# Separate x2 and y tables, and a stored second product, in a four-layer graph network

## The chip, the cores and the metric

The kernel runs on one core of a Trainium2 chip. The core has TensorE (PE, with its weight loads shown as PEld), VectorE (DVE), ScalarE (ACT), GpSimd (POOL), SyncE (SP) and 16 DMA engines that all queues share. The metric is device microseconds of one execution.

## The reference, cut to what matters

100,000 nodes with 128 features (F) each and 25,000 directed edges pass four residual layers, each of the form x = x + layer(relu(layernorm(x))). The third and fourth are what the change touches:

```
# layer L2: sum over neighbours, then two dense layers with batch norm over all nodes
h = (1 + eps) * h + segment_sum(h[dst], src)
h = relu(batchnorm(h @ w1 + b1))
h = relu(batchnorm(h @ w2 + b2))
x3 = x2 + h
# layer L3: weighted neighbour sum, one dense product
out = x3 + segment_sum(w * (relu(layernorm(x3)) @ W3)[dst], src)
```

In the kernel's names, x2 is the node table after layer two, y is h @ w1 for every node, and the second product (called y2 below) is relu(batchnorm(y)) @ w2.

## The kernel before, in words

Everything is fp32. Tables of all nodes lie in HBM; a stage streams them in groups of 256 nodes (J = 2 rows to a partition) or 512 nodes (J4 = 4 rows to a partition, ND4 = 196 groups). Edges are sorted, padded to tiles of 128, and handled two tiles at a time (NS = 99 steps). Each engine runs its own program; semaphores and step lags set the order. `steps_at(k, r, lag, n)` means: in iteration k, do step k - lag. `drive` interleaves several streams per iteration and unrolls by four, and each engine works through its stream in order.

The stages, in order: tables, sort and dense pass 1 (writes x2 for all nodes, `dense1_*`); three edge stages; `l1_*`, which scatters new x2 rows (L1708); `l2_*` beside dense pass 2 (`dense2_*`: reads x2, writes y); `replace_y_rows`, which scatters y of nodes that have edges (L2003); the batch-norm pass; and the last stage.

Table layout: `xy_d` holds for each node a row of x2 (512 bytes) followed by a row of y (512 bytes). Dense pass 1 writes both halves, the y half as zeros out of `X2Z`. Dense pass 2 reads the x2 halves and writes the y halves in 512-byte pieces. Row numbers used by indirect DMAs are doubled (L1634, L1831, L1833, L1990).

The batch-norm pass (lines 2076 to 2170) computes, for each group of 512 nodes: load y (L2091), four PE transposes into PSUM (L2156), ACT relu with the first batch norm folded into scale and bias (L2142), PE matmul with w2 (L2164), and DVE statistics straight from PSUM (L2122). The product is then dropped. Beside it POOL gathers the x2 and y rows of the neighbour of each edge tile (`GXY`, L2107), and SP stores them into `edge_d` (L2096).

The last stage interleaves, per iteration, one edge step with two dense steps. A dense step reads x2 and y of 512 nodes (`XYB`, one 512 KB load, L2188) and computes everything again: four transposes (L2237), relu (L2206), matmul with w2 (L2244), relu with the second batch norm (L2213), four transposes back (L2252), addition of x2 on DVE (L2224), store of x3 into the output (L2193). An edge step does the same for 256 edge rows (L2414, L2358, L2421, L2368, L2441, and DVE additions L2322 and L2323), then layer L3's sums (L2384, L2386) and product (L2433). POOL scatters finished rows over the output (L2455) once the dense groups up to there are written.

On DVE the order of one iteration is: `l3_dve_rows` (with L2322 and L2323 in it), first dense step, `l3_dve_sums`, second dense step. On PE it is: `l3_pe_turn`, first dense step, `l3_pe_sums` (which makes what L2322 reads), second dense step. In PSUM the dense part of this stage has three single buffers, `bank[0]`, `bank[1]` and `bank[2]`.

Of the kernel before, what the change touches and what calls it, by code (L numbers as in the profile page):

```python
# [103 lines left out]
def gnn_kernel(nc, N, E, d, out):  # L104
# [34 lines left out]
    xy_d = dram("xy_d", [2 * N, F])  # L139
    node_xy = xy_d.rearrange("(n c) f -> n (c f)", c=2)  # L140
    x2_rows, y_rows = node_xy[:, 0:F], node_xy[:, F:2 * F]
# [18 lines left out]
    with top:  # L160
# [353 lines left out]
        zeroed = sig("zeroed")  # L514
# [16 lines left out]
        X2Z = sb("X2Z", [128, 4, J, 2 * F], fp32, edge_mem)  # L531
# [12 lines left out]
        x2_groups = by_group(x2_rows, J)  # L544
        xy_groups = by_group(node_xy, J)
        y_groups = by_group(y_rows, J)
# [5 lines left out]
        def dense1_sp(sp):  # L552
            def emit(k, r):
# [6 lines left out]
                for s, b in steps_at(k, r, 4, ND):  # L560
                    P = rows_in(s)
                    sp.wait_ge(d_x1.sem, d_x1.at(s))
                    sp.sem_inc(sp_fence, 1)
                    if isinstance(s, int) and s == 0:
                        sp.wait_ge(zeroed.sem, 1)
                        sp.sem_inc(sp_fence, 1)
                    sp.dma_start(group(xy_groups, s, NF), X2Z[0:P, b, :, :]).then_inc(x_out.sem(b), 16)
            return emit

        def dense1_dve(dve):  # L570
            if not dense_at[0]:
                dve.memset(X2Z[:, :, :, F:2 * F], 0.0).then_inc(zeroed.sem, 1)

            def emit(k, r):
# [13 lines left out]
                for s, b in steps_at(k, r, 3, ND):  # L588
# [3 lines left out]
                    dve.tensor_tensor(X2Z[0:P, b, :, 0:F], dX[0:P, b, :, :],  # L592
# [3 lines left out]
                    dve.tensor_tensor(X2Z[0:P, b, :, 0:F], X2Z[0:P, b, :, 0:F],  # L596
# [1019 lines left out]
        def l1_dve(dve):  # L1616
            def emit(k, r):
                for s, b in steps_at(k, r, 7, NS):
                    sums_ready(dve, s)
                    dve.wait_ge(fetched2.sem(b), fetched2.at(s, b))  # L1620
                    if begun(s - 4):
# [12 lines left out]
                    dve.tensor_scalar(idx2[:, b, :], by_d.key_s[:, bass.ds(J * s, J)], 2, None, ALU.mult) \  # L1634
                        .then_inc(idx_ready2.sem, 1)
# [57 lines left out]
        def l1_pool(pool):  # L1693
            def emit(k, r):
# [7 lines left out]
                for s, b in steps_at(k, r, 8, NS):  # L1702
# [4 lines left out]
                    for j in range(J):  # L1707
                        pool.indirect_dma_start(  # L1708
                            xy_d, bass.IndirectOffsetOnAxis(ap=idx2[:, b, j:j + 1], axis=0), OUT[:, b, j, :], None,
                            bounds_check=2 * N - 1, oob_is_err=False).then_inc(scattered.sem(b), 16)  # L1710
# [94 lines left out]
        idx_ready.open(2), stored.open(1), stored2.open(1), fetched.open(1), gathered.open(2 * J), ln_made.open(4), rooted.open(1), ln2_made.open(5), rooted2.open(1), h2_made.open(1), turned.open(1)  # L1805
# [6 lines left out]
        def l2_dve(dve):  # L1812
            def emit(k, r):
# [13 lines left out]
                for s, b in steps_at(k, r, 0, NS):  # L1827
                    if begun(s - UNROLL):
                        dve.wait_ge(gathered.sem(b), gathered.at(s - UNROLL, b))
                    dve.sem_inc(dve_fence, 1)  # L1830
                    dve.tensor_scalar(idx[:, b, :], by_s.other[:, bass.ds(J * s, J)], 2, None, ALU.mult) \  # L1831
                        .then_inc(idx_ready.sem, 1)
                    dve.tensor_scalar(idx2[:, b, :], by_s.key_g[:, bass.ds(J * s, J)], 2, None, ALU.mult) \  # L1833
                        .then_inc(idx_ready.sem, 1)
# [23 lines left out]
        def l2_pool(pool):  # L1858
            def emit(k, r):
                for s, b in steps_at(k, r, 1, NS):  # L1860
# [11 lines left out]
                    gather(pool, xy_d, s, b, G)  # L1872
                    for j in range(J):
                        pool.indirect_dma_start(XE[:, b, j, 0:F], None, xy_d,
# [92 lines left out]
        def replace_y_rows(rows_v, buf):  # L1967

            idx_ready.open(1), fetched.open(1), scattered.open(J)
            with nc.Block() as block:  # L1970
# [12 lines left out]
                def _(dve):  # L1983
                    def emit(k, r):
                        for s, b in steps_at(k, r, 0, NS):
                            if begun(s - 4):
# [3 lines left out]
                            dve.tensor_scalar(idx[:, b, :], by_s.key_s[:, bass.ds(J * s, J)], 2, 1, ALU.mult, ALU.add) \  # L1990
                                .then_inc(idx_ready.sem, 1)
# [3 lines left out]
                def _(pool):  # L1995
                    def emit(k, r):
                        for s, b in steps_at(k, r, 0, NS):
# [4 lines left out]
                            for j in range(J):  # L2002
                                pool.indirect_dma_start(  # L2003
                                    xy_d, bass.IndirectOffsetOnAxis(ap=idx[:, b, j:j + 1], axis=0),
                                    buf[:, b, j, :], None, bounds_check=2 * N - 1, oob_is_err=False) \
# [47 lines left out]
        p_s = sig("p_s").open(1)  # L2053
        p_z = sig("p_z").open(1)
        p_b = sig("p_b").open(1)
        p_x = sig("p_x").open(1)
        y4, xy4 = by_group(y_rows, J4), by_group(node_xy, J4)
# [18 lines left out]
        yb = shared(0, 4, b=4, j=J4)  # L2076
        z2 = pair[:, :, :, :].rearrange("p b r w -> p b (r w)")
        GD = UNROLL
        gathered.open(J), stored.open(1)
        with ExitStack() as ph:  # L2080
            GXY = sb("GXY", [128, GD, J, 2 * F], fp32, ph)
            with nc.Block() as block:
                @block.sync
                def _(sp):
                    for n in range(max(ND4, 2 * (NS + 4))):
                        if n < ND4:
                            b, P = n % 4, rows4(n)
                            if n >= 4:
                                sp.wait_ge(p_t.sem, p_t.at(n - 4))
                                sp.sem_inc(sp_fence, 1)  # L2090
                            sp.dma_start(yb[0:P, b], group(y4, n, NF4)).then_inc(y_in.sem(b), 16)  # L2091
                        s = n // 2 - 3
                        if n % 2 and 0 <= s < NS:
                            sp.wait_ge(gathered.sem(s), gathered.at(s, s))
                            sp.sem_inc(sp_fence, 1)
                            sp.dma_start(edge_v[s][:, :, 0:2 * F], GXY[:, s % GD, :, :]).then_inc(stored.sem(s), 16)  # L2096
# [424 lines left out]
```

## Time and profile before

| | us |
|---|---|
| median of 3 runs | 7529.42 (7528.66 to 7542.52) |
| the profiled execution's own time | 7537.8 |
| its span, first to last instruction | 7536.1 |
| tables, sort, dense pass 1 | 0 to 1712 |
| edge stages of layers one and two | 1712 to 4366 |
| `l2_*` beside dense pass 2, then dense pass 2 alone | 4366 to 6062 |
| `replace_y_rows` | 6062 to 6326 |
| batch-norm pass | 6326 to 6660 |
| last stage | 6660 to 7536 |

Over the whole span PE is busy 65%, DVE 69%, ACT 47% and POOL 39%; the DMA engines move 956.79 MB. No engine bounds the kernel throughout, so the time has to be read stage by stage. The stage borders are read from the first and last starts of the lines of each stage.

### The profile page before, as it was taken

What the parts mean: (1) busy time and instruction counts of PE and PEld (TensorE: products, weight loads), DVE (VectorE), ACT (ScalarE), POOL (GpSimd) and SP (SyncE); (2) the same over time, 40 slices, a digit from 0 to 9 for tenths busy, and PEclk for the clock granted to TensorE, in tenths of its full rate; (3) what the DMA queues carried; (4) which work ended last, traced back from release to release, by engine and by line L of the source; (5) the groups of instructions that cost most, each with busy time, mean ns of one, the idle gap of its engine ahead of it and who ended that gap; (6) DMA issues with size and microseconds to landing.
All of it is one profiled execution on the core that took longest, in us unless ns stands there. A gap on an engine that the chain in (4) does not pass through costs nothing. (4 is left out here: it accounts for less than half of the span.)

```text
span 7536.1 us, 152550 instructions
## 1 busy us (share of the span) xinstructions
PE 4926.0 (65%) x22056; PEld 3259.4 (43%) x22056; DVE 5201.3 (69%) x21692; ACT 3559.2 (47%) x8853; POOL 2909.6 (39%) x2985
## 2 busy tenths in 40 slices
PE   6777677762338886776555545555888812988887
PEld 3555344541116665555333324344444401445554
DVE  7888788874546666887888857777888822445555
ACT  2555244542323334554555545555555501455554
POOL 1222167226766662222555544443000066522222
PEclk9999999995559999999555556666555556999999
DMA  1333143334446664444344454444333335998886
GB/s 59 109 109 109 53 94 99 110 99 95 99 94 109 112 112 105 111 110 106 93 96 98 98 82 108 108 109 106 94 93 94 93 93 160 332 301 277 276 275 199
DMA packets 1183866, 956.79 MB, mean 127 GB/s; under 512 B 186423, under 2 KB 1023249, under 8 KB 1183636
## 3 DMA queue, kind: packets, MB, share of 16 engines
q1 hardware_dynamic: 1085556, 816.38, 38.2%
q0 software_dynamic: 98080, 138.27, 8.6%
q14 instruction: 199, 1.63, 0.1%
q8 instruction: 31, 0.51, 0.0%
HBM read 584.14 MB, written 375.80 MB: 127 GB/s over the span
## 5 line engine op out<-in xcount | busy, mean ns | idle before, releaser
L509 ACT ACTIVATE dense_mem<-dense_mem,dnm,drs 128x128 f32<-128x128 f32 x1564 | 686.6, 486 | 532.3 <-DVE dnm L494 532.3
L823 PE MATMUL bank<-M,S 128*128 128x128 f32 (+2 forms) x1584 | 538.9, 437 | 557.6 <-DVE OUT L1176 321.1
L1097 POOL DMA_INDIRECT sorted_d<-row,place_i x392 | 376.8, 961 | 901.3 <-DVE place_i L1065 836.3
L737 PE MATMUL bank<-dense_mem,w 128*128 128x256 f32 (+1 forms) x782 | 469.0, 702 | 378.8 <-DVE dense_mem L677 363.7
L823 PEld LDWEIGHTS bank<-M,S 128*128 128x128 f32 x1584 | 359.7, 274 | 780.1 <-issue 455.4
L504 ACT ACTIVATE drs<-dmv,ln_eps 128x2 f32<-128x2 f32 (+1 forms) x782 | 230.1, 294 | 807.0 <-DVE dmv L482 800.0
L799 POOL DMA_INDIRECT G<-in_x_dram,idx x396 | 373.5, 943 | 574.3 <-DVE XE L1460 455.2
L799 POOL DMA_INDIRECT G<-a_d,idx x396 | 401.8, 1015 | 403.4 <-issue 327.1
L2003 POOL DMA_INDIRECT xy_d<-OUT,idx x198 | 194.7, 983 | 907.5 <-DMA OUT<-edge_d 855.0
L835 ACT ACTIVATE M<-bank 1x128 f32<-1x128 f32 (+2 forms) x788 | 209.2, 265 | 706.4 <-PE bank L823 451.3
L1087 PE MATMUL bank<-hot,ident 128*128 128x512 f16 x776 | 236.0, 386 | 374.0 <-DVE place L1057 374.0
L477 DVE BATCH_NORM_STATS2 dst<-dense_mem 128x6 f32<-128x128 f32 x1564 | 376.3, 282 | 143.1 <-issue 124.7
L2455 POOL DMA_INDIRECT out_dram<-X,key_s_by_src x198 | 196.9, 995 | 677.4 <-DVE X L2288 311.8
L645 PE MATMUL bank<-dense_mem,w1r 128*128 128x256 f32 x1564 | 422.5, 393 | 14.0 <-DVE dense_mem L585 9.7
L636 PE MATMUL bank<-w2lr,dense_mem 128*128 128x128 f32 x3128 | 423.2, 279 | 0.9 <-ACT dense_mem L615 0.8
L737 PEld LDWEIGHTS bank<-dense_mem,w 128*128 128x128 f32 x782 | 192.0, 305 | 525.0 <-DVE dense_mem L677 525.0
L636 PEld LDWEIGHTS bank<-w2lr,dense_mem 128*128 128x128 f32 x3128 | 382.5, 193 | 6.2 <-ACT dense_mem L615 1.5
L1296 ACT ACTIVATE hid<-bank,b 128x256 f32<-128x256 f32 x396 | 166.2, 471 | 398.1 <-PE bank L1257 398.1
L615 ACT ACTIVATE dense_mem<-bank,b 128x256 f32<-128x256 f32 (+1 forms) x782 | 325.4, 466 | 53.1 <-PE bank L645 43.3
L799 POOL DMA_INDIRECT G<-xy_d,idx x198 | 186.7, 943 | 421.5 <-issue 378.4
L721 PE MATMUL bank<-ident,dense_mem 128*128 128x128 f32 (+1 forms) x782 | 250.6, 421 | 140.2 <-ACT dense_mem L509 138.5
L2156 PE MATMUL bank<-ident,dense_mem 128*128 128x128 f32 (+1 forms) x784 | 125.4, 284 | 314.9 <-DMA dense_mem<-xy_d 302.3
(277 smaller groups left out, 14545.8 us busy)
## 6 DMA issues: line engine op xcount, KB each, us to landing
xy_d<-X2Z SPq DMA_DIRECT2D x390, 256.0 KB, 2.2
XYB<-xy_d SPq DMA_DIRECT2D x195, 512.0 KB
KQ<-keys_dst SPq DMA_DIRECT2D x396, 128.0 KB
EDGE<-edge_d SPq DMA_DIRECT2D x99, 512.0 KB
dense_mem<-in_x_dram SPq DMA_DIRECT2D x390, 128.0 KB
dense_mem<-xy_d SPq DMA_DIRECT2D x390, 128.0 KB
xy_d<-dense_mem SPq DMA_DIRECT2D x390, 128.0 KB
dense_mem<-xy_d SPq DMA_DIRECT2D x195, 256.0 KB
```

Of the source, the lines that this page charges most:

```text
L477: last = dve.bn_stats(st[0:P, j, :], X[0:P, j, :])
L504: act.activation(rs[0:P, :], mv[0:P, :, 1], ACT.Sqrt, bias=ln_eps[0:P, :]).then_inc(rooted.sem, 1)
L509: last = act.activation(dest[0:P, j, :], X[0:P, j, :], ACT.Relu, bias=nm[0:P, j:j + 1], scale=rs[0:P, j:j + 1])
L615: act.activation(dhid[:, b % 2, m, 0:J * P], bank[1][:, m * W:m * W + J * P], ACT.Relu, bias=b1[:, m:m + 1]).then_inc(d_hid_sb.sem, 1)
L636: last = pe.matmul(bank[2][0:P, j * F:(j + 1) * F], dhid[:, b % 2, m, j * P:(j + 1) * P], w2lr[:, m, F:2 * F], start=(m == 0), stop=(m == 1))
L645: pe.matmul(bank[1][:, m * W:m * W + J * P], w1r[:, m * 128:(m + 1) * 128], dhT[:, b % 2, 0:J * P], start=True, stop=True).then_inc(d_hid. ...
L721: last = pe.transpose(bank[0][:, j * P:(j + 1) * P], dh[0:P, b % 2, j, :], ident[0:P, 0:P])
L737: pe.matmul(bank[1][:, 0:J * P], w1[:, :], dhT[:, b % 2, 0:J * P], start=True, stop=True) \
L799: pool.indirect_dma_start(buf[:, b, j, :], None, table, bass.IndirectOffsetOnAxis(ap=idx[:, b, j:j + 1], axis=0)) \
L823: pe.matmul(SS4[:, j, 0:width], S[:, b % 2, j, :], M[:, b % 2, j, 0:width], start=True, stop=True) \
L1087: last = pe.matmul(bank[4 + b % 2][:, :], ident16[:, :], hot[:, u, :], start=False, stop=True, skip_group_check=True)
L1097: pool.indirect_dma_start(out_rows, bass.IndirectOffsetOnAxis(ap=place_i[:, b, :], axis=0), row[:, b, :], None) \
```

## The change

`xy_d` is split into `x2_d` and `y_d`. Dense pass 1 writes x2 alone, and the row numbers are no longer doubled. In `l2_*` the gathered neighbour rows of x2 are also stored to `edge_d` there; in the batch-norm pass POOL gathers only y rows. The batch-norm pass gets an ACT copy of the second product from PSUM into SBUF (`y2b`), DVE takes its statistics from that copy, and SP stores it, still transposed, to a new table `y2_d`. The last stage's dense step reads y2 and x2 (two loads of 256 KB): the first four transposes, the first relu and the matmul are gone. Its transposes back alternate between two PSUM banks. On DVE the additions L2322 and L2323 move from `l3_dve_rows` to the end of `l3_dve_sums`.

```diff
-    xy_d = dram("xy_d", [2 * N, F])
+    x2_d = dram("x2_d", [N, F])
+    y_d = dram("y_d", [N, F])
+    y2_d = dram("y2_d", [128 * ND4, 128 * J4])
...
-                    sp.dma_start(group(xy_groups, s, NF), X2Z[0:P, b, :, :]).then_inc(x_out.sem(b), 16)
+                    sp.dma_start(group(x2_groups, s, NF), dOut[0:P, b, :, :]).then_inc(x_out.sem(b), 16)
...
-                dve.memset(X2Z[:, :, :, F:2 * F], 0.0).then_inc(zeroed.sem, 1)
...
-                    dve.tensor_scalar(idx[:, b, :], by_s.other[:, bass.ds(J * s, J)], 2, None, ALU.mult) \
-                        .then_inc(idx_ready.sem, 1)
+                    dve.tensor_copy(idx[:, b, :], by_s.other[:, bass.ds(J * s, J)]).then_inc(idx_ready.sem, 1)
...
                     sp.dma_start(own_v[s][:, :, 0:F], XE[:, b, :, 0:F]).then_inc(stored.sem(b), 16)
+                    sp.dma_start(edge_v[s][:, :, 0:F], G[:, b]).then_inc(stored.sem(b), 16)
...
# batch-norm pass, SP
                         sp.dma_start(yb[0:P, b], group(y4, n, NF4)).then_inc(y_in.sem(b), 16)
+                    m = n - 5
+                    if 0 <= m < ND4:
+                        sp.wait_ge(p_c.sem, p_c.at(m))
+                        sp.sem_inc(sp_fence, 1)
+                        sp.dma_start(y2_v[m][:, 0:J4 * rows4(m)], y2b[:, m % 4, 0:J4 * rows4(m)]) \
+                            .then_inc(y2_out.sem(m), 16)
...
-                            sp.dma_start(edge_v[s][:, :, 0:2 * F], GXY[:, s % GD, :, :]).then_inc(stored.sem(s), 16)
+                        sp.dma_start(edge_v[s][:, :, F:2 * F], G[:, s % UNROLL]).then_inc(stored.sem(s), 16)
# batch-norm pass, ACT
+                    for s, b in steps_at(k, r, 3, ND4):
+                        P = rows4(s)
+                        act.wait_ge(p_y.sem, p_y.at(s))
+                        if begun(s - 4):
+                            act.wait_ge(p_s.sem, p_s.at(s - 4))
+                        if begun(s - 4):
+                            act.wait_ge(y2_out.sem(b), y2_out.at(s - 4, b))
+                        act.activation(y2b[:, b, 0:J4 * P], bank[2 + b % 2][:, 0:J4 * P], ACT.Copy) \
+                            .then_inc(p_c.sem, 1)
# last stage, SP, ACT, DVE, PE
-                    sp.dma_start(XYB[0:P, b, :, :], group(xy4, s, NF4)).then_inc(xy_in.sem(b), 16)
+                        sp.wait_ge(p_z.sem, p_z.at(s - ND8))
+                        sp.sem_inc(sp_fence, 1)
+                    sp.dma_start(Y2B[:, b, 0:J4 * P], y2_v[s][:, 0:J4 * P]).then_inc(y2_in.sem(b), 16)
...
+                    sp.dma_start(X2B[0:P, b, :, :], group(x4_groups, s, NF4)).then_inc(x2_in.sem(b), 16)
...
-                    act.activation(a1[:, b % 2, 0:J4 * P], bank[0][:, 0:J4 * P], ACT.Relu,
-                                   bias=bn[:, 1:2], scale=bn[:, 0:1]).then_inc(p_a.sem, 1)
...
-                    act.activation(z2[:, b % 2, 0:J4 * P], bank[1][:, 0:J4 * P], ACT.Relu,
+                    act.activation(z2[:, b % 2, 0:J4 * P], Y2B[:, b, 0:J4 * P], ACT.Relu,
...
-                        last = pe.transpose(bank[0][:, j * P:(j + 1) * P], XYB[0:P, b, j, F:2 * F], ident[0:P, 0:P])
...
-                    pe.matmul(bank[1][:, 0:J4 * P], w2[:, :], a1[:, b % 2, 0:J4 * P],
-                              start=True, stop=True).then_inc(p_y.sem, 1)
...
-                    if begun(s - 1):
-                        pe.wait_ge(p_x.sem, p_x.at(s - 1))
+                    if begun(s - 2):
+                        pe.wait_ge(p_x.sem, p_x.at(s - 2))
                     for j in range(J4):
-                        last = pe.transpose(bank[2][0:P, j * F:(j + 1) * F], z2[:, b % 2, j * P:(j + 1) * P],
+                        last = pe.transpose(bank[b % 2][0:P, j * F:(j + 1) * F], z2[:, b % 2, j * P:(j + 1) * P],
```

## Rows read from the trace of the kernel before

**Rows 1.** Windows, one row per stage: busy us (instructions), granted clock, DMA share, rate.
```profile
core 0: us, PE busy (x) PEld busy (x) DVE busy (x) ACT busy (x) POOL busy (x), PEclk, DMA share, GB/s
...
4366.00:5250.00 884.00, 473.03 (x1610) 337.46 (x1610) 613.14 (x2927) 500.52 (x1504) 373.86 (x396) 0.62 0.48 105
5250.00:6062.00 812.00, 669.87 (x1727) 348.98 (x1726) 655.91 (x2868) 413.98 (x1150) 0.00 (x0) 0.50 0.32 93
...
6326.00:6660.00 334.00, 278.51 (x1176) 146.46 (x1176) 158.60 (x218) 152.50 (x198) 187.18 (x198) 0.95 1.01 309
6660.00:7536.00 876.00, 732.24 (x4138) 465.75 (x4138) 468.50 (x1687) 497.32 (x887) 196.93 (x198) 0.97 0.82 263
```

**Rows 2.** Waits in the last stage: us in total, times, longest us.
```profile
DVE OUT L2322 <- PE bank L2441: 294.1, 99, 3.9
```

**Rows 3.** Waits in the last stage, PE.
```profile
PE bank L2252 <- DVE ystat_mem L2224: 107.8, 95, 2.4
```

**Rows 4.** Groups by line, last stage, PE: busy us, mean ns, idle before.
```profile
L2244 PE MATMUL bank<-a,w 128*128 128x512 f32 x392 | 201.3, 595 | 0.4 <-ACT pair L2213 0.3
...
L2237 PE MATMUL bank<-ident,XYB 128*128 128x128 f32 (+1 forms) x784 | 118.7, 275 | 14.1 <-DMA XYB<-xy_d 13.1 <-ACT a L2206 1.0
```

**Rows 5.** The line L2322: duration ns, first and last start.
```profile
L2322 DVE TENSOR_TENSOR OUT<-EDGE,bank x99: 420/421/423, 6686.2 to 7507.2; 128x256 f32<-128x256 f32 x99
```

**Rows 6.** Timeline of DVE, first and last work of one iteration.
```profile
7002.51 0.42 DVE L2322 TENSOR_TENSOR OUT<-EDGE,bank 128x256 f32<-128x256 f32 x1 [2.80 <-PE bank L2441]
...
7007.49 0.60 DVE L2315 TENSOR_SCALAR S<-KQ,key_p_by_src,nrm 128x128 f32<-128x128 f32 x2
```

**Rows 7.** Timeline of SP's queue, issues of one iteration.
```profile
7014.59 0.38 SPq L2344 DMA_DIRECT2D EDGE<-edge_d  x1
...
7016.00 0.33 SPq L2188 DMA_DIRECT2D XYB<-xy_d  x1
```

**Rows 8.** Windows: steady batch-norm pass, start of the last stage, steady last stage.
```profile
6380.00:6620.00 240.00, 215.61 (x914) 112.55 (x913) 106.54 (x153) 118.51 (x153) 143.86 (x154) 0.99 1.09 333
6664.00:6668.00 4.00, 1.47 (x6) 1.10 (x7) 0.00 (x0) 0.78 (x1) 0.00 (x0) 0.50 1.01 402
6700.00:7460.00 760.00, 654.40 (x3758) 417.11 (x3758) 423.88 (x1523) 452.64 (x808) 175.15 (x176) 1.00 0.87 277
```

**Rows 9.** DMA in the batch-norm pass: packets and bytes; issues with KB each.
```profile
DMA packets 139570, 103.21 MB, mean 309 GB/s; under 512 B 7882, under 2 KB 133226, under 8 KB 139562
...
dense_mem<-xy_d SPq DMA_DIRECT2D x195, 256.0 KB
edge_d<-GXY SPq DMA_DIRECT2D x99, 256.0 KB
```

**Rows 10.** DMA in the last stage; the last figure is us to landing.
```profile
DMA packets 103808, 230.24 MB, mean 263 GB/s; under 512 B 12612, under 2 KB 25286, under 8 KB 103780
...
out_dram<-ystat_mem SPq DMA_DIRECT2D x195, 256.0 KB, 6.2
```

**Rows 11.** Groups by line, whole span: ACT's relu and a PSUM copy.
```profile
L2142 ACT ACTIVATE a<-bank,bn 128x512 f32<-128x512 f32 x196 | 152.0, 776 | 155.3 <-PE bank L2164 154.0 <-DVE bn L2042 1.3
...
L710 ACT ACTIVATE dense_mem<-bank 128x256 f32<-128x256 f32 x391 | 141.3, 361 | 1.7 <-PE bank L737 1.7
```

**Rows 12.** The tile X2Z: the memset that the change removes.
```profile
L572 DVE MEMSET X2Z<- x1: 912/912/912, 106.4 to 106.4; 128x1024 f32 x1
```

**Rows 13.** Waits of SP's queue, whole span.
```profile
SPq L1887 <- ACT XE L1904: 440.4, 99, 8.1
```

**Rows 14.** Timeline of PE in the batch-norm pass: two steps either side of a clock change.
```profile
6532.80 1.92 PE L2164 MATMUL bank<-a,w 128*128 128x512 f32 x2
...
6535.36 1.91 PE L2164 MATMUL bank<-a,w 128*128 128x512 f32 x2
...
6537.80 1.02 PE L2164 MATMUL bank<-a,w 128*128 128x512 f32 x2
...
6539.09 1.02 PE L2164 MATMUL bank<-a,w 128*128 128x512 f32 x2
```

More of the change, by code:

```diff
@@ L543, in gnn_kernel @@
         dyT = shared(6, 7, b=2)
[L544 to L546 removed]
+        x2_groups = by_group(x2_d, J)
+        y_groups = by_group(y_d, J)
         def rows_in(s):
@@ L1871, in emit @@
                         pool.sem_inc(pool_fence, 1)
-                    gather(pool, xy_d, s, b, G)
+                    gather(pool, x2_d, s, b, G)
                     for j in range(J):
-                        pool.indirect_dma_start(XE[:, b, j, 0:F], None, xy_d,
+                        pool.indirect_dma_start(XE[:, b, j, 0:F], None, x2_d,
                                                 bass.IndirectOffsetOnAxis(ap=idx2[:, b, j:j + 1], axis=0)) \
@@ L2053, in gnn_kernel @@
         p_s = sig("p_s").open(1)
+        p_c = sig("p_c").open(1)
+        y2_out = slots("y2_out").open(1)
         p_z = sig("p_z").open(1)
@@ L2076, in gnn_kernel @@
         yb = shared(0, 4, b=4, j=J4)
+        y2b = shared(4, 8, b=4)
         z2 = pair[:, :, :, :].rearrange("p b r w -> p b (r w)")
[L2078 removed]
         gathered.open(J), stored.open(1)
[L2080 to L2094, printed above, removed]
[L2095 to L2166 removed]
@@ L2175, in gnn_kernel @@
         ND8 = 8
-        xy_in = Slots(y_in.sems + x_in.sems).open(1)
-        xy_in.base = y_in.base + x_in.base
+        y2_in = Slots(y_in.sems + y2_out.sems).open(1)
+        y2_in.base = y_in.base + [16 * len(range(b, ND4, 4)) for b in range(4)]
+        x2_in = Slots(x_in.sems + stored2.sems).open(1)
+        x2_in.base = x_in.base + stored2.base
         written = sig("written").open(1)
-        XYB = sb("XYB", [128, ND8, J4, 2 * F])
+        X2B = sb("X2B", [128, ND8, J4, F])
+        Y2B = sb("Y2B", [128, ND8, J4 * 128])
+        p_x.open(1)
         def last_dense_sp(sp):
@@ L2221, in emit @@
                     dve.wait_ge(p_b.sem, p_b.at(s))
+                    dve.wait_ge(x2_in.sem(b), x2_in.at(s, b))
                     if begun(s - 4):
                         dve.wait_ge(x3_out.sem(b), x3_out.at(s - 4, b % 4))
-                    dve.tensor_tensor(x3_rows[0:P, b % 4, :, :], XYB[0:P, b, :, 0:F],
-                                      bank[2][0:P, :].rearrange("p (j f) -> p j f", j=J4), ALU.add) \
+                    dve.tensor_tensor(x3_rows[0:P, b % 4, :, :], X2B[0:P, b, :, :],
+                                      bank[b % 2][0:P, :].rearrange("p (j f) -> p j f", j=J4), ALU.add) \
                         .then_inc(p_x.sem, 1)
@@ L2230, in emit @@
             def emit(n, r):
[L2231 to L2238 removed]
                 for s, b in steps_of(n, r, 4, ND4):
                     P = rows4(s)
[L2241 to L2247 removed]
                     pe.wait_ge(p_z.sem, p_z.at(s))
[L2249 to L2250 removed]
+                    if begun(s - 2):
+                        pe.wait_ge(p_x.sem, p_x.at(s - 2))
                     for j in range(J4):
[L2252 removed]
+                        last = pe.transpose(bank[b % 2][0:P, j * F:(j + 1) * F], z2[:, b % 2, j * P:(j + 1) * P],
                                             ident[:, :])
@@ L2289, in emit @@
                                       ALU.add).then_inc(prod_b_sb.sem, 1)
+                for s, b in steps_at(k, r, 5, NS):
+                    dve.wait_ge(hid_ps.sem, hid_ps.at(s))
+                    if begun(s - 4):
+                        dve.wait_ge(msg_made.sem, msg_made.at(s - 4))
+                    dve.tensor_tensor(EX[:, b], EDGE[:, b, :, 0:F], jview(E2[:, 0:W]), ALU.add).then_inc(prod_sb.sem, 1)
+                    dve.tensor_tensor(X4[:, bass.ds(J * s, J), :], EDGE[:, b, :, 2 * F:3 * F], jview(E2[:, W:2 * W]),
+                                      ALU.add).then_inc(prod_sb.sem, 1)
             return emit
@@ L2317, in emit @@
                     last.then_inc(same_made.sem, 1)
-                for s, b in steps_at(k, r, 5, NS):
-                    dve.wait_ge(hid_ps.sem, hid_ps.at(s))
-                    if begun(s - 4):
-                        dve.wait_ge(msg_made.sem, msg_made.at(s - 4))
-                    dve.tensor_tensor(EX[:, b], EDGE[:, b, :, 0:F], jview(E2[:, 0:W]), ALU.add).then_inc(prod_sb.sem, 1)
-                    dve.tensor_tensor(X4[:, bass.ds(J * s, J), :], EDGE[:, b, :, 2 * F:3 * F], jview(E2[:, W:2 * W]),
-                                      ALU.add).then_inc(prod_sb.sem, 1)
                 for s, b in steps_at(k, r, 6, NS):
```

199 lines of the change are left out of this document (94 added, 105 removed).

## The prediction

> **What bounds the kernel now.** I read the windows by stage first, because shares over the whole span mix stages with different limits. The change touches five of the stages, and only two of them are near a limit that it moves [rows 1]: the batch-norm pass, where the DMA share is 1.01 and every compute engine has idle time, and the last stage, where PE is busy 732 of 876 us at the full clock.
>
> The waits of the last stage come next. DVE stands still for 294 us, 3.0 us in each of 99 iterations, until PE has made what L2322 reads [rows 2]. PE stands still for 108 us until DVE has freed the single output bank [rows 3]. So the stage is a ring of PE and DVE in which PE is the longer part. Its period is the distance from the first to the last L2322 over 98 gaps: (7507.2 - 6686.2) / 98 = 8.38 us [rows 5].
>
> The batch-norm pass is bound by transfers: in its steady part the DMA share is 1.09 at 333 GB/s [rows 8]. At that rate its 103.2 MB take 310 us of the stage's 334 [rows 9]; the other 24 us are head and tail.
>
> **The change, part by part: the last stage.** Per iteration it removes two times the transposes L2237 and the matmul L2244: 118.7 + 201.3 = 320 us of PE's 732 [rows 1, 4]. What is left is 412 us, or 4.2 us in each of 99 iterations. Alternating banks and the later place of L2322 and L2323 on DVE take away both waits of the ring. What is late next? I price each candidate per iteration.
> - PE: 4.2 us at the present clock.
> - DVE: from the start of L2322 to the end of L2315 in one iteration is 8.09 - 2.51 = 5.6 us, with all its work and small waits in it [rows 6].
> - SP: six issues become eight. From the EDGE issue to the XYB issue, two places on, is 1.41 us, so 0.7 us apiece [rows 7]: 5.6 us. SP also holds the later loads behind its wait on DVE's L2224.
> - DMA: the bytes stay, 230 MB, or 2.33 MB in an iteration [rows 10]: two 512 KB loads become four of 256 KB. At 277 GB/s, the rate now, with a DMA share of 0.87, that is 8.4 us; at the batch-norm pass's 333 GB/s it is 7.0; at the 402 GB/s of the first loads it is 5.8 [rows 8].
>
> DMA is therefore late next. I take 7.0 us. The 402 GB/s is 4 us of nothing but large loads, while the stage also stores and scatters, as the batch-norm pass does. The load of EDGE, which is issued only one iteration ahead, cannot stand behind a long queue, which speaks against more. Gain: (8.38 - 7.0) x 98 = 135 us; the bounds are 0 (8.4) and 253 us (5.8).
>
> **The batch-norm pass.** Bytes: y stays at 51.2 MB (100,000 rows of 512 bytes); the GXY gather and its store fall from 26 MB each to 13; the store of y2 adds 51.2. In all 128.4 MB against 103.2 [rows 9]. At 333 GB/s that is 385 us, 75 more. But the y loads go from 100,000 pieces of 512 bytes to 25,000 of 2 KB, y2 adds 25,000 of 2 KB, and packets fall from 139,570 to about 90,000. I split the present 310 us into bytes at 402 GB/s (257 us) and the rest, 53 us, over the packets (0.38 ns each). The new pass is then 319 + 34 = 353 us, or 1.8 us a step. The bounds are 385 us (all cost in bytes) and what ACT needs if transfers cost nothing. ACT does a relu of 776 ns and the new copy, which lies between the 361 ns of a copy half as wide and twice that [rows 11]: 1.14 to 1.50 us a step, at most 294 us. I take 45 us more, near the split; the bounds are -16 and +75. The copy, the wait of PE on it and DVE's statistics from SBUF cost nothing while ACT's step stays under 1.8 us of transfers; without that cover ACT's 1.5 us would set the step.
>
> A rule that would price these transfers otherwise stands in the Trainium skill, "DMA: Bandwidth & Descriptors", section "Where 436 GB/s comes from": between HBM and SBUF about 358 GB/s binds. The 402 GB/s over 4 us exceeds it [rows 8]. By the page the pass would take 359 us and the last stage's iteration 6.5 us, and the profiled time would be some 7406 us; I keep the measured rates.
>
> **The other stages.** Dense pass 1 loses one memset of 0.9 us ahead of DVE's first step [rows 12]: -1 us. Its stores halve, which nobody waits for. In `l2_*` SP issues one more 128 KB store in each of 99 steps, 0.7 us apiece, 70 us if it lay open. It is hidden: SP waits 440 us there for ACT [rows 13], the DMA share is 0.48, and DVE is the busy engine [rows 1]. POOL's reuse of G now also waits for this store, four steps on. The copies of row numbers replace multiplications one for one. `replace_y_rows` keeps its count of scatters.
>
> **Sum.** 7537.8 - 135 + 45 - 1 = 7446.8 us for the profiled execution, which lies 8.4 above the median of the runs. So I predict 7438 us.
>
> **Rivals.**
>
> *The last stage falls to the compute ring.* DVE's and SP's 5.6 us decide, with transfers at up to 402 GB/s, about 5.8 us: a gain of 253, and 7320 us. For it: the share of 0.87 leaves DMA room, and the loads are issued steps ahead. Against it: that rate was seen only with loads alone.
>
> *PE's clock falls in the last stage.* In `l2_*` PE was busy 473 of 884 us and the mean granted clock was 0.62; alone, dense pass 2 kept PE busy 670 of 812 us at 0.50, which is the 1.2 GHz level, from first to last [rows 1]. After the change PE works 4.2 of 7 us, in short groups with waits between. What it costs: a batch-norm step takes 2.56 us at the lower level and 1.29 at the upper [rows 14], so 4.2 us becomes 8.3, the ring is back at its old period and of the change little but the 44 us of loss remains: 7529 - 8 + 44 = 7565 us. It decides from the point at which PE spends most of the stage at 1.2 GHz; with the clock half and half I expect an iteration near 7.6 us, which is still faster. Against it: at 1.2 GHz PE would have no pauses left, and in the batch-norm pass unbroken work brought the clock back [rows 14].
> The Trainium skill, "TensorE: Matmul & The Clock Gate", section "A second HAM failure mode: psum-queue depth-cycling", says that a PE that pauses briefly and often between groups of matmuls can swing between the two levels. By that rule the last stage would come to lie between 7 and 8.3 us an iteration; the last stage of before, which has such pauses, shows none of it.
>
> *The store of y2 becomes the wait.* `y2b` has four buffers, so a copy waits for the store of four steps before. A 256 KB store takes 6.2 us to land in the last stage [rows 10]. The loop is copy (0.65), issue (0.7) and landing: 7.6 us for four steps, 1.9 us a step, hardly above the forecast. But the DMA share is higher here. At 8.5 us to land it is 2.46 a step, 482 us, which is 172 more; with the other terms that gives 7565 us. The point from which it eats the whole gain is a landing of 7.7 us (2.27 a step).
>
> *The transfers keep their 277 GB/s.* Then the last stage stays at 8.4 us and the change costs its 44 us: 7573 us. For it: the share of 0.87 may be all that SP's order of issue allows. Against it: nearly nobody waits for a load now.
>
> **How the numbers follow.** The forecast has 0.50, its own range being 6.6 to 7.4 us an iteration and +20 to +75 in the batch-norm pass: 7374 to 7507. The compute ring has 0.14, the clock 0.16, the y2 store 0.10, the unchanged rate 0.10. A change within 0.2% (15 us) can hardly be told from none here. Faster: 0.50 + 0.14, plus 0.05 of the clock (half and half) and 0.05 of the store, 0.74. Same: 0.07, from the milder parts of those two. Slower: the rest, 0.19. The range 7325 to 7540 leaves out half of the compute ring below, and above it most of the clock and of the unchanged rate.
>
> **What the profile of the changed kernel would show.** Right: the first and last start of L2322's successor some 690 us apart; a DMA share near 1 in the last stage with PE or ACT waiting for EDGE or the y2 load; the wait of DVE on L2441 gone; a batch-norm pass of 365 to 395 us; the stages before it unmoved. Wrong: a granted clock under 0.9 in the last stage (the clock); ACT's copy waiting for the store (the y2 loop); a period near 5.8 with DVE without pauses (the ring); a last stage near 876 us with DMA share under 0.9 (the rate).

## The result, and the profile after

The changed kernel takes 7317.94 us (median of 4 runs, 7313.76 to 7320.16) against 7529.04 us of the kernel before: a ratio of 0.9715, interval 0.9698 to 0.9732. It is faster by some 211 us; 7438 us was forecast, and 7317.94 lies below the range (7325 to 7540). The profiled execution took 7319.34 us, its span 7317.6 us.

Windows of the changed kernel, one row per stage; they answer to [rows 1], with the same columns.
```profile
4366.00:5240.00 874.00, 470.66 (x1612) 338.51 (x1612) 611.16 (x2927) 499.24 (x1506) 373.51 (x396) 0.62 0.51 121
5240.00:6052.00 812.00, 669.43 (x1726) 348.94 (x1725) 656.46 (x2870) 413.57 (x1149) 0.00 (x0) 0.50 0.30 93
...
6316.00:6672.00 356.00, 283.07 (x1176) 139.97 (x1176) 152.01 (x211) 258.92 (x393) 186.77 (x198) 0.97 1.00 359
6672.00:7317.00 645.00, 485.95 (x2962) 329.89 (x2962) 463.77 (x1695) 350.52 (x691) 197.03 (x198) 0.95 0.97 358
```
Read the lengths against [rows 1]: the last stage falls from 876 to 645 us (-231), the batch-norm pass grows from 334 to 356 (+22), and what lies ahead of both is 10 us shorter, all of it in the stage `l2_*` (884 to 874). The three add up to the 219 us between the two spans. The 10 us are not the change's: e6 below, which has the old `l2_*`, has its first transposes of the batch-norm pass at 6322.2 us, the changed kernel at 6322.1.

The line of the EDGE addition in the changed kernel; it answers to [rows 5].
```profile
L2287 DVE TENSOR_TENSOR OUT<-EDGE,bank x99: 407/414/422, 6701.9 to 7291.2; 128x256 f32<-128x256 f32 x99
```
(7291.2 - 6701.9) / 98 = 6.01 us an iteration, where it was 8.38. The 2.37 us by 98 are the 231 us.

Windows of the changed kernel, steady batch-norm pass and steady last stage; they answer to [rows 8].
```profile
6370.00:6570.00 200.00, 166.65 (x698) 81.63 (x696) 81.23 (x117) 154.26 (x234) 109.37 (x116) 1.00 1.05 383
6720.00:7200.00 480.00, 378.29 (x2345) 257.66 (x2344) 362.95 (x1331) 277.31 (x548) 154.28 (x155) 0.98 1.04 383
```
In both stages the DMA share is over 1 and the rate 383 GB/s; before it was 333 and 277. PE has 100 us of idle time in the last stage and still keeps a granted clock of 0.98. The rate of the last stage in 40 slices of 16 us shows that its best stretches reach 398 GB/s, close to the 402 of the first loads in [rows 8]:
```profile
GB/s 181 392 393 392 353 380 323 320 395 398 398 398 397 359 396 398 395 396 380 391 385 378 387 392 391 388 393 390 389 377 373 388 388 389 397 387 391 222 46 15
```

DMA of the changed kernel in the batch-norm pass and in the last stage; they answer to [rows 9, 10].
```profile
DMA packets 88599, 127.93 MB, mean 359 GB/s; under 512 B 10923, under 2 KB 35499, under 8 KB 88586
...
DMA packets 133061, 230.79 MB, mean 357 GB/s; under 512 B 15843, under 2 KB 29541, under 8 KB 133036
```
The bytes are those forecast (128 and 230 MB); the packets of the batch-norm pass fall by 51,000, those of the last stage rise by 29,000.

Waits in the last stage of the changed kernel: us in total, times, longest us; they answer to [rows 2, 3].
```profile
ACT haT L2352 <- PE bank L2408: 161.8, 97, 3.9
...
PE bank L2408 <- DMA EDGE<-edge_d: 121.3, 90, 3.1
...
DVE OUT L2287 <- PE bank L2435: 7.7, 5, 4.1
...
PE bank L2245 <- DVE ystat_mem L2232: 0.8, 3, 0.4
```
The two waits of the old ring are gone, from 294.1 to 7.7 us and from 107.8 to 0.8. In their place PE waits for the load of EDGE, and ACT for PE behind it.

ACT's groups in the batch-norm pass of the changed kernel; they answer to [rows 11].
```profile
L2139 ACT ACTIVATE a<-bank,bn 128x512 f32<-128x512 f32 x196 | 151.6, 774 | 53.9 <-PE bank L2162 51.5 <-DVE bn L2030 1.3 <-issue 0.8
...
L2148 ACT ACTIVATE dense_mem<-bank 128x512 f32<-128x512 f32 x196 | 116.7, 596 | 25.1 <-PE bank L2170 22.2 <-DVE ystat_mem L2119 0.9
```
The new copy takes 596 ns, so ACT needs 1.37 us a step (estimated at 1.14 to 1.50). No wait for the landing of a y2 store shows there.

### The profile page after: what moved, and what is told of

The parts are those of the page before. It is cut to its first block and busy times, and to the rows that moved or that the text cites. A ratio compares the mean times of both kernels' runs of the same rounds, so it can differ in the third digit from the quotient of the medians.

```text
span 7317.6 us, 151471 instructions
## 1 busy us (share of the span) xinstructions
PE 4677.7 (64%) x20880; PEld 3115.9 (43%) x20880; DVE 5188.0 (71%) x21691; ACT 3516.8 (48%) x8853; POOL 2909.4 (40%) x2985
## 5 line engine op out<-in xcount | busy, mean ns | idle before, releaser
L1991 POOL DMA_INDIRECT y_d<-OUT,idx x198 | 194.7, 983 | 907.4 <-DMA OUT<-edge_d 858.0
L790 POOL DMA_INDIRECT G<-x_d,idx x198 | 186.7, 943 | 426.0 <-issue 383.2
```

Source lines behind the costliest of these rows:

```text
L790: pool.indirect_dma_start(buf[:, b, j, :], None, table, bass.IndirectOffsetOnAxis(ap=idx[:, b, j:j + 1], axis=0)) \
```

## The experiments

Two theories were set against each other for the last stage. The rate theory: the transfers of 2.33 MB an iteration hold it, at a rate that was forecast too low. The ring theory: a loop of waits between EDGE's load, PE and DVE holds it. Beside them stood the question what each part of the change is worth.

**e1, e2, e3: the order and the banks undone.**
```diff
 (e1: moved from l3_dve_sums back into l3_dve_rows, ahead of lag 6)
+                for s, b in steps_at(k, r, 5, NS):
+                    dve.wait_ge(hid_ps.sem, hid_ps.at(s))
...
 (e2)
-                    if begun(s - 2):
-                        pe.wait_ge(p_x.sem, p_x.at(s - 2))
+                    if begun(s - 1):
+                        pe.wait_ge(p_x.sem, p_x.at(s - 1))
...
-                        last = pe.transpose(bank[b % 2][0:P, j * F:(j + 1) * F], z2[:, b % 2, j * P:(j + 1) * P],
+                        last = pe.transpose(bank[0][0:P, j * F:(j + 1) * F], z2[:, b % 2, j * P:(j + 1) * P],
```


> The two DVE additions L2287 and L2288 stand again among DVE's rows part, ahead of the first dense half, as in the kernel before; all else is the changed kernel. Rate theory (the last stage is held by transfers at about 385 GB/s, 6.0 us an iteration for 2.33 MB): no change beyond 0.2 percent, 7318 us, while the wait for PE that comes back (up to 2.97 us an iteration) fits into DVE's idle 1.4 us and what PE idles. Ring theory (the loop load of EDGE, PE, DVE, release of the EDGE buffer holds it): DVE releases the buffer about 2 us earlier or PE makes it wait; the iteration moves by 0.3 us or more in either direction, 30 us or more in the total.

> The last transposes go to a single bank again, each step waiting for DVE's addition of the step before; the order on DVE stays the new one. Rate theory: within 0.2 percent of 7318 us. Ring theory: PE's wait of 1.1 us an iteration comes back on the loop, up to 108 us in all, 7345 to 7425 us.

> Order on DVE and the single bank of the kernel before, with the lags of the output part as before (relu one half step later, transposes one later); the y2 table stays. If what the reuse takes off PE is all that counts: the old ring of 8.38 us less 3.2 us of PE work is 5.2 us, under the 6.0 us of transfers: within 0.5 percent of 7318 us. If the two waits of the old ring (2.97 and 1.09 us an iteration) stay on the path beside the transfers: 7 us an iteration or more, 7415 us or more.

Measured: e1 7577.6 us, ratio 1.0067 (1.0053 to 1.0081), slower than the kernel before. e2 7431.6 us, 0.9872 (0.9856 to 0.9887). e3 7690.05 us, 1.0217 (1.0203 to 1.0231). e2 lies just over the ring theory's upper end; the rate theory's "no change" fell three times, so the transfers hold the iteration only while both waits of the old ring are gone. And nobody had e1's and e3's size: a last stage with the same products and transposes taken off PE came out longer than the old one.

The line of the EDGE addition in e1, and windows of its last stage: a slow stretch, a fast one, the whole.
```profile
L2315 DVE TENSOR_TENSOR OUT<-EDGE,bank x99: 420/421/423, 6698.3 to 7546.8; 128x256 f32<-128x256 f32 x99
```
```profile
6880.00:6900.00 20.00, 15.35 (x60) 9.56 (x60) 9.02 (x34) 7.57 (x14) 3.93 (x4) 0.66 0.72 230
7060.00:7080.00 20.00, 12.26 (x75) 8.06 (x74) 13.65 (x50) 9.02 (x18) 4.91 (x5) 0.97 0.91 296
6720.00:7200.00 480.00, 340.21 (x1651) 218.63 (x1651) 257.39 (x940) 204.89 (x387) 106.17 (x108) 0.81 0.85 268
```
Timeline of e1, DVE and PE: start, duration, what it waited for.
```profile
6852.94 0.42 DVE L2315 TENSOR_TENSOR OUT<-EDGE,bank 128x256 f32<-128x256 f32 x1 [2.37 <-PE bank L2435]
...
6855.35 0.66 PE L2245 MATMUL bank<-ident,pair 128*128 128x128 f32 x4 [2.53 <-DVE ystat_mem L2232]
...
6857.00 1.02 PE L2415 MATMUL bank<-haT,w 128*128 128x512 f32 x2
...
6860.11 0.42 DVE L2315 TENSOR_TENSOR OUT<-EDGE,bank 128x256 f32<-128x256 f32 x1 [1.84 <-PE bank L2435]
...
6864.35 1.92 PE L2415 MATMUL bank<-haT,w 128*128 128x512 f32 x2
...
6879.05 0.42 DVE L2315 TENSOR_TENSOR OUT<-EDGE,bank 128x256 f32<-128x256 f32 x1 [4.70 <-PE bank L2435]
6889.24 0.42 DVE L2315 TENSOR_TENSOR OUT<-EDGE,bank 128x256 f32<-128x256 f32 x1 [4.86 <-PE bank L2435]
```
From 6852.94 to 6860.11 an iteration takes 7.17 us: DVE waits for PE's L2435, then does its rows part and its L2232, for which PE waits 2.53 us in turn. Soon after such pauses the product L2415 takes 1.92 us instead of 1.02, which is the 1.2 GHz level instead of 2.4 GHz, and an iteration takes 10.19 us. The mean clock is 0.81 and the mean iteration (7546.8 - 6698.3) / 98 = 8.66 us. So the old order costs 1.16 us over the 6.01 by its waits, and 1.49 more by the clock. In e3 the clock is lower still:
```profile
6720.00:7200.00 480.00, 351.03 (x1512) 222.82 (x1513) 241.99 (x857) 188.36 (x352) 98.86 (x100) 0.73 0.78 247
```
In e2 the ring of waits lasts, with little of the clock's fall (the same window of e2); its total is 114 us over the changed kernel's:
```profile
6720.00:7200.00 480.00, 339.88 (x1958) 213.60 (x1956) 301.39 (x1107) 236.34 (x459) 127.52 (x128) 0.95 0.95 318
```

**e5: the clock by itself.** e1, with work in PE's pause.
```diff
                     pe.wait_ge(p_z.sem, p_z.at(s))
+                    for _ in range(6 if r % 2 else 0):
+                        pe.matmul(bank[2][:, 0:128], w2[:, :], w2[:, :], start=True, stop=True)
                     if begun(s - 2):
```


> As e1_order_back (additions back ahead of the first half), but in the pause in which PE waits 2.5 us for DVE's L2232 it makes six products of 128 columns that nobody reads, some 1.8 us of work; the path between PE and DVE keeps its waits. In e1 an iteration took 7.17 us where the granted clock was at 2.4 GHz and 10.1 us where PE fell to 1.2 GHz. Clock theory (e1's loss is half the order's wait and half the clock): the clock stays at 0.95 or more and the iteration near 7.2 us: 8.66 - 7.2 = 1.46 us by 98, 143 us less than e1, 7435 us. Rival (the waits alone cost it, the clock only follows): more work on PE gives nothing, 7570 to 7650 us.

Measured: 7434.86 us, ratio 0.9873 (0.9858 to 0.9889). The line and the window of the last stage of e5:
```profile
L2317 DVE TENSOR_TENSOR OUT<-EDGE,bank x99: 420/421/423, 6702.6 to 7407.8; 128x256 f32<-128x256 f32 x99
```
```profile
6720.00:7200.00 480.00, 403.29 (x2787) 303.03 (x2785) 308.81 (x1125) 238.65 (x464) 127.91 (x130) 1.00 0.96 323
```
With more work, none of it useful, the clock stays at 1.00, the iteration is (7407.8 - 6702.6) / 98 = 7.20 us, and 143 us of e1's loss are gone, as the clock theory had it. The waits' part, 1.2 us an iteration, is left.

**e4: fewer bytes in the last stage.**
```diff
-                    sp.dma_start(X2B[0:P, b, :, :], group(x4_groups, s, NF4)).then_inc(x2_in.sem(b), 16)
+                    if b % 2 == 0:
...
+                        sp.dma_start(X2B[0:P, b, :, :], group(x4_groups, s, NF4)).then_inc(x2_in.sem(b), 16)
```


> Every second load of x2 in the last stage is left out (the addition uses the neighbour's buffer, so half of the output rows add the wrong rows of x2): 0.26 MB of 2.33 MB an iteration, the order and the waits otherwise alike. Rate theory: 11 percent less per iteration, 6.01 to 5.35 us, 65 us in all, 7253 us, with the transfer rate unchanged at about 385 GB/s. Ring theory: the iteration stays between 5.8 and 6.0 us, 7298 us or more, and the rate falls to 350 GB/s.

Measured: 7276.05 us, ratio 0.9663 (0.9648 to 0.9678), 42 us under the changed kernel, between the two. The line and the window of e4:
```profile
L2289 DVE TENSOR_TENSOR OUT<-EDGE,bank x99: 405/414/422, 6699.1 to 7257.5; 128x256 f32<-128x256 f32 x99
```
```profile
6720.00:7200.00 480.00, 400.14 (x2489) 271.00 (x2488) 381.82 (x1411) 294.54 (x582) 165.50 (x166) 0.98 1.01 359
```
5.70 us an iteration: less than 6.01, so fewer bytes help; more than the 5.35 that 383 GB/s would allow, and the rate falls to 359. The edit also takes one of SP's eight issues out of the iteration, so e4 alone does not tell bytes from issues. In e11 below all eight stay, with fewer bytes, and the iteration is 5.76 us. What holds e4 at 5.70 was not separated; the loop of DVE, priced at 5.6 us ahead, lies just below.

**e10: EDGE loaded earlier.** Eight buffers, the load issued two iterations sooner, four buffers each for x2 and y2.
```diff
-                for s, b in steps_at(k, r, 2, NS):
-                    if begun(s - 4):
-                        sp.wait_ge(prod_sb.sem, prod_sb.at(s - 4))
+                for s, b in steps8(k, r, 0, NS):
+                    if begun(s - 8):
+                        sp.wait_ge(prod_sb.sem, prod_sb.at(s - 8))
```


> Eight buffers for EDGE instead of four, each load issued two iterations earlier; for the room, four buffers each for x2 and y2 (x2 issued two half steps later). Bytes as in the changed kernel. Rate theory (384 GB/s holds the iteration of 6.01 us): no change, 7303 to 7333 us. Ring theory (late EDGE loads, which PE waits 143 us for, hold it): the iteration goes to DVE's 5.6 to 5.7 us as in e4_less_x2, 7280 to 7290 us.

Measured: 7338.53 us, ratio 0.9739 (0.9726 to 0.9753): no gain, and rather a loss of some 20 us. The line in e10:
```profile
L2319 DVE TENSOR_TENSOR OUT<-EDGE,bank x99: 404/412/422, 6693.9 to 7305.2; 128x256 f32<-128x256 f32 x99
```
6.24 us an iteration. PE's wait for EDGE is gone, but another has come in its place (waits of e10 from 6720 to 7200 us):
```profile
PE bank L2247 <- DVE ystat_mem L2234: 99.9, 92, 6.6
```
L2234 is DVE's addition of x2, whose buffers are four here instead of eight. So e10 takes one wait away and brings another, and does not decide between the two theories; with the x2 buffers kept it might.

**e8: the tables interleaved again.** Everything else as in the changed kernel.
```diff
-    x2_d = dram("x2_d", [N, F])
-    y_d = dram("y_d", [N, F])
+    xy_d = dram("xy_d", [2 * N, F])
+    node_xy = xy_d.rearrange("(n c) f -> n (c f)", c=2)
+    x2_d, y_d = node_xy[:, 0:F], node_xy[:, F:2 * F]
...
```


> The changed kernel with x2 and y interleaved in one table as before (y loads of the batch-norm pass and x2 loads of the last stage in pieces of 512 bytes, 75,000 more packets in each of the two stages); y2, order and banks as in the changed kernel. If a packet costs 0.38 ns beside its bytes, as the prediction's split had it: 28 us more in each, 7375 us. If pieces of 512 bytes set the rate to the 333 GB/s of the kernel before: 385 us for the steady batch-norm pass and 7.0 us an iteration, about 7465 us. If the piece plays no part: 7318 us.

Measured: 7375.83 us, ratio 0.9798 (0.9785 to 0.9812). The transposes of the batch-norm pass and the EDGE addition, first of the changed kernel, then of e8:
```profile
L2162 PE MATMUL bank<-ident,dense_mem x784: 228/273/476, 6322.1 to 6668.1; 128*128 128x128 f32 x195, 40*128 40x40 f32 x1
```
```profile
L2178 PE MATMUL bank<-ident,dense_mem x784: 228/273/477, 6320.6 to 6693.6; 128*128 128x128 f32 x195, 40*128 40x40 f32 x1
...
L2303 DVE TENSOR_TENSOR OUT<-EDGE,bank x99: 406/414/423, 6730.8 to 7349.9; 128x256 f32<-128x256 f32 x99
```
The pass takes 373 us between its first and last transposes instead of 346, the iteration 6.32 us instead of 6.01: 27 and 30 us for 75,000 more packets in each, 0.36 and 0.40 ns a packet. That is the price of a packet in the prediction's split (0.38 ns).

The 30 us of the last stage have a rival that no run separates: SP's issues. Between 6720 and 7200 us SP's queue waited for DVE, and the issue of an x2 load took (min, median and longest ns), first in the changed kernel, then in e8:
```profile
SPq L2337 <- DVE X L2288: 48.8, 67, 4.7
L2202 SPq DMA_DIRECT2D X2B<-x_d x156: 332/333/1254, 6722.7 to 7197.2; - x156
...
SPq L2353 <- DVE X L2304: 11.5, 14, 1.8
L2218 SPq DMA_DIRECT2D X2B<-xy_d x150: 545/571/684, 6720.8 to 7199.0; - x150
```
In e8 an issue takes 0.24 us longer, twice an iteration, and SP hardly waits any more, so its eight issues can set the 6.32 us as well. In the batch-norm pass SP has slack in both kernels, waiting for ACT (6370 to 6570 us), and the 27 us there are the cleaner measure. The two waits, and the window of e8:
```profile
SPq L2084 <- ACT dense_mem L2148: 51.3, 109, 1.2
...
SPq L2097 <- ACT dense_mem L2164: 42.3, 96, 0.8
...
6370.00:6570.00 200.00, 160.17 (x643) 73.82 (x642) 74.71 (x108) 144.59 (x215) 100.83 (x107) 1.00 1.08 353
```
More packets bring the rate from 383 to 353 GB/s, not to the 333 of the kernel before.

**e6: the order alone, on the kernel before.**
```diff
 (kernel before: L2322 and L2323 moved from l3_dve_rows to the end of l3_dve_sums)
+                for s, b in steps_at(k, r, 5, NS):
+                    dve.wait_ge(hid_ps.sem, hid_ps.at(s))
...
```


> The kernel before with the two DVE additions alone moved to the sums part; tables, recomputation and single banks as before. If the place of the additions is worth its 1.15 us an iteration by itself: PE's 7.4 us of work bound the iteration, 8.38 - 7.4 = 1 us by 98, 7430 us. If it pays only beside the lighter PE: no change beyond 0.3 percent of 7528 us.

Measured: 7384.62 us, ratio 0.9808 (0.9794 to 0.9821): more than forecast. The transposes of the batch-norm pass, the EDGE addition and the window of e6:
```profile
L2156 PE MATMUL bank<-ident,dense_mem x784: 228/273/476, 6322.2 to 6637.5; 128*128 128x128 f32 x195, 40*128 40x40 f32 x1
...
L2294 DVE TENSOR_TENSOR OUT<-EDGE,bank x99: 406/415/417, 6674.9 to 7356.3; 128x256 f32<-128x256 f32 x99
```
```profile
6720.00:7200.00 480.00, 480.00 (x2842) 320.30 (x2840) 320.89 (x1145) 348.52 (x609) 131.89 (x135) 1.00 0.95 330
```
PE is busy in all of the 480 us, and the iteration falls from 8.38 to (7356.3 - 6674.9) / 98 = 6.95 us. The 7.4 us of work that were expected came from PE's busy time in the old stage; the same instructions now take 6.95, so that sum overstated the work.

**e7 and e9: what y2 costs and gives.** e7 leaves out the store of y2; e9 has the new tables and order, but makes both products again in the last stage.
```diff
 (e7)
-                        sp.dma_start(y2_v[m][:, 0:J4 * rows4(m)], y2b[:, m % 4, 0:J4 * rows4(m)]) \
-                            .then_inc(y2_out.sem(m), 16)
...
 (e9, last stage)
+                    sp.dma_start(Y2B[0:P, b, :, :], group(y4, s, NF4)).then_inc(y2_in.sem(b), 16)
...
+                        last = pe.transpose(bank[0][:, j * P:(j + 1) * P], Y2B[0:P, b, j, :], ident[0:P, 0:P])
...
```


> The store of y2 is left out, and the last dense pass loads the rows of y in its place (as many bytes, wrong values in the output of all nodes); the copy on ScalarE stays. Rate theory (the batch-norm pass is held by 128 MB at 381 GB/s): 51 MB less, transfers need 201 us, ACT's 1.37 us a step and PE's 283 us are next, the pass falls from 356 to 300 us, 7262 us in all. If the copy or PE sets the step already: less than 15 us.

> The changed kernel's tables and order on DVE, without y2: the batch-norm pass takes its statistics from PSUM and stores nothing, the last dense pass loads y and makes both products again, in the single banks of the kernel before. If the y2 round trip is what the change gains by beside the order: no better than e6_order_alone, 7385 us. If the store of y2 costs in the batch-norm pass what the reuse gives back: the pass as in e7 (75 us less than in the changed kernel), the iteration as in e6, PE busy without pause at 6.95 us (92 us more than the changed kernel's): 7318 - 83 + 92 = 7327 us, level with the changed kernel.

Measured: e7 7235.3 us, ratio 0.9611 (0.9597 to 0.9624); e9 7332.75 us, ratio 0.9734 (0.972 to 0.9747). The transposes of the batch-norm pass in e7; the same, the EDGE addition and the steady batch-norm pass in e9:
```profile
L2153 PE MATMUL bank<-ident,dense_mem x784: 229/273/478, 6315.7 to 6586.5; 128*128 128x128 f32 x195, 40*128 40x40 f32 x1
```
```profile
L2145 PE MATMUL bank<-ident,dense_mem x784: 229/273/476, 6314.4 to 6586.0; 128*128 128x128 f32 x195, 40*128 40x40 f32 x1
...
L2292 DVE TENSOR_TENSOR OUT<-EDGE,bank x99: 403/415/416, 6621.1 to 7302.1; 128x256 f32<-128x256 f32 x99
...
6370.00:6570.00 200.00, 198.74 (x908) 115.30 (x907) 105.93 (x152) 117.81 (x152) 142.86 (x152) 1.00 0.96 298
```
Without the store the pass takes 271 us, 75 less (the 300 expected for PE and ACT was too much). Without the reuse the iteration is 6.95 us, 92 us more in all. The round trip of y2 gives 92 and costs 75; e9 and the changed kernel, 0.9734 and 0.9715, have intervals that overlap. The window of e9 also warns of a reading: PE is busy in 198.74 of 200 us there and holds the pass, and still the DMA share is 0.96. A share near 1 does not by itself show that transfers hold a stage.

Leaving out the store also spares SP its wait for ACT's copy, behind which the next loads of y stand in SP's program (51.3 us of 200 in the changed kernel). How the 75 us divide between the bytes and this wait is open.

**e11 and e12: y2 in 16 bits.**
```diff
-    y2_d = dram("y2_d", [128 * ND4, 128 * J4])
+    y2_d = dram("y2_d", [128 * ND4, 128 * J4], mybir.dt.float16)
...
-        Y2B = sb("Y2B", [128, ND8, J4 * 128])
+        Y2B = sb("Y2B", [128, ND8, J4 * 128], mybir.dt.float16)
```


> The y2 table and its buffers in 16-bit floats (half the bytes of y2, rounded; statistics from the rounded values), all else as in the changed kernel. Rate theory: the batch-norm pass loses 25.6 MB and ends at what PE and ACT need, some 271 us between its first and last transposes instead of 346 (as e7); the last stage's iteration becomes e4's 5.70 us: 7318 - 75 - 31 = 7212 us. If ACT or DVE take longer on 16-bit data, or the rate falls with the smaller pieces of 1 KB: 7250 us or more.

> e11_y2_half and e10_edge_earlier together. Rate theory: 2.07 MB an iteration at 384 GB/s is 5.4 us, under DVE's loop of 5.6 us, so the early loads give at most 0.1 us an iteration over e11: 7200 to 7212 us. Ring theory (EDGE's loads late): 5.4 us or less, 7180 us.

Measured: e11 7262.18 us, ratio 0.9636 (0.9623 to 0.9649), which beats both kernels at the price of rounding y2; e12 7274.98 us, 0.9657 (0.9644 to 0.9671), no better. The transposes of the batch-norm pass and the EDGE addition of e11, its windows of both stages, and the wait of SP's queue from 6720 to 7200 us:
```profile
L2162 PE MATMUL bank<-ident,dense_mem x784: 228/273/474, 6324.5 to 6645.9; 128*128 128x128 f32 x195, 40*128 40x40 f32 x1
L2287 DVE TENSOR_TENSOR OUT<-EDGE,bank x99: 405/412/422, 6678.3 to 7243.1; 128x256 f32<-128x256 f32 x99
...
6370.00:6570.00 200.00, 176.53 (x763) 92.42 (x762) 88.18 (x127) 165.03 (x254) 119.78 (x128) 1.00 1.02 333
6720.00:7200.00 480.00, 395.10 (x2446) 267.86 (x2444) 375.22 (x1381) 289.74 (x572) 161.64 (x162) 0.98 1.01 354
...
SPq L2337 <- DVE X L2288: 13.8, 12, 2.0
```
The gain is 56 us where 106 were expected. In the last stage the iteration is (7243.1 - 6678.3) / 98 = 5.76 us, close to e4's 5.70. SP waits 13.8 us of 480 there, so its eight issues nearly fill the iteration, as the 5.6 us that the prediction priced them at. The batch-norm pass takes 321 us between its first and last transposes instead of 346: 25 us where 75 were expected, at 333 GB/s instead of 383. The pieces of y2 are as many as before and half as long, and SP's wait for ACT's copy is still there; which of the two holds the pass is not shown.

## Why the prediction was wrong

Direction and place were right: the gain lies in the last stage, and the batch-norm pass gives some of it back. The bound was right too, as far as it is shown: PE waits for EDGE, at a rate close to the best seen. By terms, the forecast sum for the profiled execution was 7446.8 us and 7319.3 came out.

**The last stage, -135 forecast, -231 measured.** The step that failed is "at the batch-norm pass's 333 GB/s it is 7.0", with "I take 7.0 us". The transfers ran at 383 GB/s and the iteration took 6.01 us. The reason given for 333, that the stage also stores and scatters as the batch-norm pass does, was the wrong one: the changed batch-norm pass stores 64 MB where the old one stored 26, gathers as well, and reaches 383 too. The 333 was no limit of the transfers that a stage of other pieces would meet. The number of packets accounts for a part of it: with y again in pieces of 512 bytes, e8 runs at 353 GB/s. What took the old pass from there to 333 is open. The next part of the prediction had a better tool, bytes at 402 GB/s and 0.38 ns a packet, and e8 bears out the price of a packet. Used on the last stage, with the 230.2 MB and 103,808 packets of [rows 10], it gives 573 + 39 = 612 us, 6.2 us an iteration in place of 7.0: 7360 us for the median. With the 133,061 packets that the stage came to have it is 6.3 us, so the split, too, falls short of the 6.01 measured.

PE's "4.2 us" an iteration was too low as well: PE is busy 485.95 us over 99 iterations, 4.9 us, so the removed lines took 246 us of busy time with them and not 320. This did not enter the sum.

**The batch-norm pass, +45 forecast, +22 measured.** More bytes and fewer packets at 383 GB/s, ACT's 1.37 us a step under the cover of 1.8 us: this fits the mechanism. But the DMA share, on which "bound by transfers" rested, does not prove it (0.96 in e9, where PE held the pass), and SP's wait for ACT's copy stands beside it. The size was off by 23 us; 383 GB/s is a little more than the split allowed for. The side sum by 358 GB/s comes to some 7402 us from the terms given, not 7406.

**Other stages, -1 forecast, -10 measured.** The profiled execution of the kernel before was long in `l2_*`. Nothing of the change shows there, and the store of `l2_*` was hidden as said.

**The rivals.** *The compute ring* (5.8 us, 7320 us, 0.14) has the right total for a reason that is only half right: its rate of up to 402 GB/s came (398 in the best stretches), and e4 and e11 show something other than bytes at 5.7 us, directly under the transfers. For the transfers as what sets 6.01 speak the rate and e4 and e11 together, where fewer bytes shorten the iteration; SP's wait for DVE (48.8 us of 480) shows that the ring is closed in part of the iterations. *PE's clock* (0.16) did not come: 0.98. But it was nearer than the text let on. "Alternating banks and the later place of L2322 and L2323 on DVE take away both waits of the ring" was written as a step to the next bound, at no price of its own; in e1, without the later place, PE pauses for 2.5 us an iteration, the mean clock is 0.81 and the whole gain is lost, and e5, with the pause filled, gets the clock and 143 us back. The Trainium skill, "TensorE: Matmul & The Clock Gate", section "A second HAM failure mode: psum-queue depth-cycling", says that in one kernel a PE that paused briefly and often between groups of matmuls swung between the two levels; e1 and e3 agree (0.81 and 0.73), the changed kernel, whose pauses were 100 of 480 us, does not (0.98). *The y2 store as the wait* and *the unchanged 277 GB/s* did not show: no wait for the landing, and 383 GB/s.

**What earns the gain.** Hardly the reuse. The later place of two additions alone, on the kernel before, gives 1.92% (e6); with the separate tables and no y2 it is 2.66% (e9), 52 us more, of which 44 lie in the batch-norm pass (315 us between its first and last transposes in e6, 272 in e9). The changed kernel has 2.85%. With the old order the rest of the change makes the kernel 0.67% slower (e1), and with the old bank as well 2.17% (e3). Whether the last 0.19% is y2's stays open at these intervals.

## What to carry to other kernels

Taking work off the busy engine can lengthen a stage: if a wait in a ring keeps that engine standing, the pauses can cost its clock as well, so break the ring first (here by the place of two instructions) and price the removed work after that. A transfer rate read in one stage need not carry to another: split it into bytes and packets, use the split on every stage of the sum, not only on the one that it was made for, and look for an engine or a queue that holds the loads back, since a DMA share near 1 does not rule one out. Before a product is stored for reuse, set what the store and the load cost in a stage bound by transfers against computing it again: here 75 us against 92.

## What the runs showed of the hardware

- Loads, stores and scatters mixed ran at 383 GB/s over 480 us on one core. The Trainium skill, "DMA: Bandwidth & Descriptors", section "Where 436 GB/s comes from", has about 358 GB/s bind between HBM and SBUF, and sets beside it a transfer measured at 425; in this trace 358 did not bind, and the measurement decides.
- The DMA share of a stretch was 0.96 at 298 GB/s while PE was busy in 198.74 of 200 us (e9), and 1.04 at 383 GB/s in the last stage of the changed kernel: the share hardly tells the two apart, the rate does.
- An issue on SP's queue for 256 KB in pieces of 512 bytes took 571 ns, in pieces of 2 KB 333 ns (e8 and the changed kernel).
- Six products that nobody reads, put into a pause of PE in each iteration, made the kernel 143 us faster (e1 to e5) by keeping the granted clock at 1.00 instead of 0.81.
- Halving the bytes of y2 with the number of its pieces unchanged took 50 GB/s off the rate of the batch-norm pass at nearly the same DMA share (383 to 333 GB/s, 1.05 to 1.02, e11). Whether pieces of 1 KB cost about as much as pieces of 2 KB in general was not tried.
